# A 4x4 patch convolution moved from four 64x64 tiles of TensorE to sixteen 32x32 tiles, in bursts that fill four banks

**Trace summary.** How to read it: one execution, slowest core, us unless ns; L and a number is a source line. 1 busy time by engine, 2 the same in 40 slices (tenths; PEclk the granted TensorE clock), 3 DMA queues, 4 the chain that set the end, 5 groups by cost and what they waited for, 6 DMA issues and landing times.

```text
span 320.3 us, 6901 instructions; the slowest of 8 cores (318.3 to 320.3 us)
## 1 busy us (share of the span) xinstructions
PE 258.5 (81%) x3112; PEld 122.2 (38%) x3112; DVE 168.0 (52%) x243; ACT 178.6 (56%) x167; POOL 1.9 (1%) x6
## 2 busy tenths in 40 slices
PE   0200002799999999999999999999999999999973
PEld 0000002433334444444444444444444444444453
DVE  0687989803444554444444444444445555555455
ACT  1300000078776667777766777777776677776620
POOL 0100000000000000000000000000000000000000
PEclk9999999999999999999999999999999999999989
DMA  7999999600000144892284129312921481157127
GB/s 182 307 334 340 346 342 311 242 2 0 2 2 0 68 140 134 209 315 112 78 203 198 68 71 261 134 65 87 276 101 65 107 289 68 65 122 277 68 113 282
DMA packets 12125, 51.13 MB, mean 160 GB/s; under 512 B 1344, under 2 KB 1344, under 8 KB 10176
## 3 DMA queue, kind: packets, MB, share of 16 engines
q1 hardware_dynamic: 11952, 50.34, 48.8%
q10 hardware_dynamic: 144, 0.36, 0.4%
HBM read 33.91 MB, written 16.78 MB: 158 GB/s over the span
## 4 chain that ended last, share of the span: by engine, by line
PE 77%; DMA 16%; DVE 3%; issue 1%; ACT 1%; DVEq 0%; SPq 0%; POOLq 0%
PE hps L359 34%; PE yps L372 32%; DMA image<-x 16%; PE zps L395 7%; PE zps L372 2%; DVE stats L323 1%; PE hps L395 1%; DVE image L302 1%; DVE image L310 0%; ACT hid L221 0%; DVE image L295 0%; SPq L172 0%; ACT ysb L235 0%; DVE members L269 0%; POOLq L84 0%
## 5 line engine op out<-in xcount | busy, mean ns | idle before, releaser
L221 ACT ACTIVATE hid<-hps,small 128x1024 f32<-128x1024 f32 x128 | 142.6, 1115 | 116.0 <-PE hps L359 116.0
L359 PE MATMUL hps<-image,small 64*64 64x512 f32 x1024 | 135.5, 589 | 0.8 <-DVE image L295 0.5
L302 DVE STREAM_TRANSPOSE image<-ysb 128x512 f32<-128x512 f32 x64 | 62.5, 1048 | 128.8 <-ACT ysb L231 126.4
L372 PE MATMUL yps<-hid,small 64*64 64x512 f32 x960 | 127.0, 589 | 0.0
L372 PEld LDWEIGHTS yps<-hid,small 64*64 64x64 f32 x960 | 39.7, 133 | 63.5 <-issue 62.8
L359 PEld LDWEIGHTS hps<-image,small 64*64 64x64 f32 x1024 | 42.5, 133 | 52.6 <-issue 50.6
L323 DVE BATCH_NORM_STATS2 stats<-image 128x6 f32<-128x512 f32 x64 | 39.3, 680 | 15.7 <-DMA image<-x 15.7
L406 PE MATMUL hps<-wconv 128*64 128x128 f32 x38 | 6.3, 329 | 42.3 <-DMA image<-x 40.6
L395 PEld LDWEIGHTS zps<-image,wconv 64*64 64x64 f32 x928 | 29.2, 133 | 14.1 <-issue 14.1
L231 ACT ACTIVATE ysb<-yps,small 128x1024 f32<-128x1024 f32 x29 | 32.1, 1107 | 0.1
L395 PE MATMUL zps<-image,wconv 64*64 64x128 f32 x928 | 31.3, 269 | 0.0
(11 more groups left out here) (29 smaller groups left out, 18.4 us busy)
## 6 DMA issues: line engine op xcount, KB each, us to landing
image<-x SPq DMA_DIRECT2D x15, 1024.0 KB, 12.5
image<-xo SPq DMA_DIRECT2D x24, 512.0 KB, 9.3
out<-image SPq DMA_DIRECT2D x23, 512.0 KB, 3.2
sums<-xo SPq DMA_DIRECT2D x8, 512.0 KB, 8.5
out<-sums SPq DMA_DIRECT2D x8, 512.0 KB, 3.8
image<-x SPq DMA_DIRECT2D x1, 512.0 KB, 11.4
image<-x SPq DMA_DIRECT2D x2, 256.0 KB, 7.9
out<-image SPq DMA_DIRECT2D x2, 256.0 KB, 3.0
```

Source lines behind the costliest of these rows:

```text
L221: nc.scalar.activation(hid[:, u % KEPT], hps[:, u % 2], ACT.Gelu, bias=b1[:, u % SETS:u % SETS + 1]).then_inc(gelu_done, 1)
L302: V.transpose(turned(TWO * j + a), ysb[:, j % 2, a]).then_inc(transposed, 1)
L359: last = T.matmul(hps[there, u % 2, i], w1[own, s * C:(s + 1) * C], image[own, TWO * j + a], start=True, stop=True)
L372: last = T.matmul(y[own, h], w2[there, s], hid[there, u % KEPT, i], start=s == 0, stop=s == SETS - 1)
```

**Old kernel.**

| What | Value |
|---|---|
| time, median of 3 runs | 323.62 us (323.39 to 323.62) |
| profiled execution, its own time | 322.04 us |
| span of that execution, slowest core | 320.3 us (cores 318.3 to 320.3) |
| TensorE matmul busy (PE) | 258.5 us (81%) |
| ScalarE busy (ACT) | 178.6 us (56%) |
| VectorE busy (DVE) | 168.0 us (52%) |
| chain that ended last | PE 77%, DMA 16%, DVE 3% |

**Computes.**

```python
def conv_ref(x, w1, b1, w2, b2, cweight):          # x: (8, 64, 256, 256), w1: (256, 64), w2: (64, 256)
    h = gelu(einsum('bchw,oc->bohw', x, w1) + b1, approximate=False)
    y = einsum('bchw,oc->bohw', h, w2) + b2
    y = y cut into 4x4 patches                      # every channel on its own from here
    y = irfft2(rfft2(y) * cweight)                  # a circular 4x4 convolution of each patch, weights by channel
    return y put back to (b, c, H, W)

m, s = mean and variance over pairs of channels     # group norm with 32 groups of 2 channels
out = x + conv_ref((x - m) / sqrt(s + 1e-5), ...)
```

**Modification.** Each `convolve` now works on sixteen 32x32 tiles. A row tile holds the 32 partitions of one channel of one half, a column tile one of four channel numbers, and the four row tiles write four banks: `yps` and `zps` together. Such a burst does the work of two former groups. The 64 chunks go in batches of 16, 16, 16, 8 and 8; a batch of 16 has 256 columns a matmul and 32 matmuls a burst, a batch of 8 has 128 columns and 64 matmuls a burst. There are 16 bursts: eight in every second couple from 8 to 22, six in each couple from 24 to 29, and two at the end. `mm2` of the next couple waits for the first of the two additions of a burst, while four `mm1` sets are placed around the burst and six instead of four hidden tiles are kept. The second x comes through a ring of four groups before it goes into the image.

```diff
-BATCH = 8
-Y_IN_Z = (1, 3)
-KEPT = 4
+QUARTERS = P // SQ
+BATCHES = (16, 16, 16, 8, 8)
+BURSTS = [(sum(BATCHES[:b]), chunks, cl, CW // (chunks * BLK)) for b, chunks in enumerate(BATCHES)
+          for cl in range(0, CL, QUARTERS * CW // (chunks * BLK))]
+LAST_BURST = len(BURSTS) - 1
+GROUPS = len(BURSTS) * NI
+RING = 4
+IN_RING = 16
+TWO_APART = range(8, 24, 2)
+ONE_APART = range(24, 30)
+BURST_PAIRS = (*TWO_APART, *ONE_APART)
+Y_IN_Z = (1, 3, 5, 7)
+KEPT = 6
...
-        wconv = sb("wconv", [P, CL, C])
+        wconv = sb("wconv", [P, CL, SQ])
...
+        def z_of(k, i):
+            return hps[:, i] if k == LAST_BURST - 1 else (yps, zps)[i][:]
...
 # ScalarE
+            for j in TWO_APART:
+                for u in range(SETS * j + 6, SETS * j + 12):
+                    gelu(u)
+                copy_y(j + 1)
+                for u in range(SETS * j + 12, SETS * j + 14):
+                    gelu(u)
+                copy_y(j + 2)
...
 # VectorE
             for j in range(COUPLES):
-                n = j - BATCH // TWO - 1
-                if 0 <= n:
-                    add_x(n)
                 if j + AHEAD < COUPLES:
                     normalize(j + AHEAD)
-                transpose(j)
+                transpose(j, 0)
+                if j in BURST_PAIRS:
+                    k = BURST_PAIRS.index(j)
+                    add_x(NI * k)
+                    add_x(NI * k + 1)
+                transpose(j, 1)
...
 # TensorE, mm2
+                if j > TWO_APART[0] and s == 0:
+                    pe.wait_ge(z_added, NI * (sum(pair < j for pair in BURST_PAIRS) - 1) + 1)
...
-                for j in range(GROUP):
-                    m, h = divmod(j, HALVES)
-                    for i in range(NI):
-                        l = g * GROUP + j
-                        last = T.matmul(z[h * C:(h + 1) * C, i, m * N:(m + 1) * N],
-                                        wconv[i * C:(i + 1) * C, l], channel(b, l, i), start=True, stop=True)
+                pe.wait_ge(transposed, first + chunks)
+                pe.wait_ge(ycopied, TWO * (j + 1))
...
+                for m in range(fours):
+                    for q in range(QUARTERS):
+                        l = cl + m * QUARTERS + q
+                        for row in range(QUARTERS):
+                            i, ch = divmod(row, CH)
+                            last = T.matmul(z_of(k, i)[q * SQ:(q + 1) * SQ, ch, m * n:(m + 1) * n],
+                                            wconv[row * SQ:(row + 1) * SQ, l], channel(first, chunks, l, row),
+                                            start=True, stop=True)
                 last.then_inc(z_ready, 1)
...
+            def burst(j):
+                first = SETS * j + 6
+                mm1(first)
+                mm1(first + 1)
+                convolve(BURST_PAIRS.index(j), j)
+                mm1(first + 2)
+                mm1(first + 3)
+            for j in TWO_APART:
+                burst(j)
+                u = SETS * (j + 1)
+                mm2(u)
+                mm2(u + 1)
+                mm1(u + 6)
+                mm2(u + 2)
+                mm1(u + 7)
+                mm2(u + 3)
+                mm1(u + 8)
+                mm1(u + 9)
+                for v in range(u + 4, u + 8):
+                    mm2(v)
+            for j in ONE_APART:
+                burst(j)
+                for v in range(SETS * (j + 1), SETS * (j + 2)):
+                    mm2(v)
...
+            for k in range(LAST_BURST - 1, LAST_BURST + 1):
+                convolve(k, COUPLES - 1)
```

More of the change, by code:

```diff
@@ L25 @@
 CH, CL = C // SQ, SQ
-BATCH = 8
[L27 to L35, removed]
+QUARTERS = P // SQ
[4 more added lines that the diff above has]
+GROUPS = len(BURSTS) * NI
+LAST = GROUPS - 1
+EVERY = CHUNKS // GROUPS
+RING = 4
+IN_RING = 16
+SUMS = 8
+TWO_APART = range(8, 24, 2)
+ONE_APART = range(24, 30)
+BURST_PAIRS = (*TWO_APART, *ONE_APART)
 STAT = 6
 FREQS = PATCH * (PATCH // 2 + 1) * 2 * 2
-SEL = CH * 2
+SEL = 2
 PARTS = (HID, SETS * C, SETS, 1, SEL, CL, P, POS)
@@ L76, in selections @@
 def selections():
-    _, ch, _, p = np.indices((NI, CH, POS, 2)).reshape(4, P)
-    return np.stack([(ch == a) & (p == b) for a in range(CH) for b in range(2)], axis=1)
+    p = np.indices((NI, CH, POS, 2))[-1].reshape(P)
+    return np.stack([p == b for b in range(2)], axis=1)
 def program(nc, x, xo, smalls, out):
@@ L98, in program @@
         ysb = sb("ysb", [P, 2, TWO, CW])
-        sums = sb("sums", [P, GROUPS, NI, CW])
-        wconv = sb("wconv", [P, CL, C])
+        sums = sb("sums", [P, RING, CH, CW])
+        wconv = sb("wconv", [P, CL, SQ])
         small = sb("small", [P, sum(PARTS)])
@@ L146, in turned, with channel @@
             return image[:, c].rearrange("p (l b) -> p b l", b=BLK)
-        def channel(b, l, i):
-            return image[i * C:(i + 1) * C, b * BATCH:(b + 1) * BATCH, l * BLK:(l + 1) * BLK]
+        def channel(first, chunks, l, row):
+            return image[row * SQ:(row + 1) * SQ, first:first + chunks, l * BLK:(l + 1) * BLK]
         def y_of(j):
             return zps[:] if j in Y_IN_Z else yps[:]
-        def z_of(n):
-            return (hps[:, 0], hps[:, 1], yps[:], zps[:])[n - FIRST_LAST] if n >= FIRST_LAST else zps[:]
+        def z_of(k, i):
+            return hps[:, i] if k == LAST_BURST - 1 else (yps, zps)[i][:]
         def sum_of(n):
-            b, g = divmod(n, GROUPS)
-            first = (b - 2) * BATCH + g * EVERY
-            return image[:, first:first + EVERY] if b >= 2 else sums[:, g]
+            first = (n - IN_RING) * EVERY
+            return sums[:, n % RING] if n < IN_RING else image[:, first:first + EVERY]
         block = ctx.enter_context(nc.Block())
@@ L182, in _ @@
                 load(piece)
-            for n in range(GROUPS):
+            for n in range(RING):
                 load_sums(n)
@@ L188, in _ @@
                 sp.dma_start(out[:, n], sum_of(n)).then_inc(x_out[n % SUMS], 16)
[L189 to L195, removed]
-            for i in range(NI):
-                sp.wait_ge(z_added, LAST + 1 + i)
-                sp.dma_start(out[:, LAST, i], sum_of(LAST)[:, i]).then_inc(x_out[LAST % SUMS], 16)
+                if 1 <= n <= IN_RING - RING:
+                    sp.wait_ge(x_out[(n - 1) % SUMS], 16 * ((n - 1) // SUMS + 1))
+                    load_sums(n - 1 + RING)
+                if IN_RING - SUMS <= n < GROUPS - SUMS:
+                    load_sums(n + SUMS)
+            for ch in range(CH):
+                sp.wait_ge(z_added, LAST + 1 + ch)
+                sp.dma_start(out[:, LAST, ch], sum_of(LAST)[:, ch]).then_inc(x_out[LAST % SUMS], 16)
             for k in range(SUMS):
-                sp.wait_ge(x_out[k], 16 * ((LAST + 1) // SUMS + (NI - 1 if k == LAST % SUMS else 0)))
+                sp.wait_ge(x_out[k], 16 * ((LAST + 1) // SUMS + (CH - 1 if k == LAST % SUMS else 0)))
         @block.gpsimd
@@ L245, in _ @@
             taps = zps[:, 0].rearrange("p (l o) -> p l o", o=POS)
-            places = wconv[:].rearrange("p l (a o q) -> p a q l o", a=CH, o=POS)
+            places = wconv[:].rearrange("p l (o q) -> p q l o", o=POS)
             for n in range(SEL):
-                last = nc.scalar.activation(places[:, n // 2, n % 2], taps, ACT.Copy, scale=sel[:, n:n + 1])
+                last = nc.scalar.activation(places[:, n], taps, ACT.Copy, scale=sel[:, n:n + 1])
             last.then_inc(wconv_ready, 1)
@@ L252, in _ @@
                 gelu(u)
-            for u in range(LAG, COUPLES * SETS + LAG):
-                if u < COUPLES * SETS:
-                    gelu(u)
+            for u in range(LAG, SETS * (TWO_APART[0] + 1) + LAG):
+                gelu(u)
                 j, s = divmod(u - LAG, SETS)
@@ L258, in _ @@
                     copy_y(j)
+            for j in TWO_APART:
[3 more added lines that the diff above has]
+                for u in range(SETS * j + 12, SETS * j + 14):
+                    gelu(u)
+                copy_y(j + 2)
+            for j in ONE_APART:
+                for u in range(SETS * j + 6, SETS * j + 10):
+                    gelu(u)
+                copy_y(j + 1)
+            for u in range(COUPLES * SETS - 2, COUPLES * SETS):
+                gelu(u)
+            copy_y(COUPLES - 1)
         @block.vector
@@ L296, in normalize, with transpose @@
                                     ALU.mult).then_inc(normed, 1)
[L298 to L302, removed]
+            def transpose(j, a):
+                dve.wait_ge(ycopied, TWO * j + a + 1)
+                V.transpose(turned(TWO * j + a), ysb[:, j % 2, a]).then_inc(transposed, 1)
             def add_x(n):
-                dve.wait_ge(z_ready, n + 1)
+                k, i = divmod(n, NI)
+                dve.wait_ge(z_ready, k + 1)
                 dve.wait_ge(xo_in[n % SUMS], 16 * (n // SUMS + 1))
@@ L309, in add_x @@
                 if n < LAST:
-                    V.tensor_tensor(part, z_of(n), part, ALU.add).then_inc(z_added, 1)
```

(81 more changed lines are left out.)

**Estimate beforehand.** TensorE was taken to bound the stage of the couples: 27 convolutions (23.5 us) become 14 bursts of 18.4 us, 5 us less, or 8 with quicker loads. Predicted 316.5 us, between 311 and 322.

**After the run.** Change in run time: +1.3%.

The changed kernel took 327.89 us (median of 4 runs, 326.82 to 328.40) against 323.62 us before: ratio 1.0133, 95% interval 1.0111 to 1.0155. It is slower by 4.3 us, 1.3%. The profiled execution took 328.40 us, with a span of 326.5 us on its slowest core and 321.2 us on its quickest.

A forecast was written before the change was run, and what follows sets the result against it.

The forecast's parts named there:

- What bounds the stage: Stage of the couples: TensorE bounds it, busy without a gap from 180 to 220 us; a set takes 0.86 us.
- twelve bursts at about 1.2 us: Stage of the couples: twelve bursts at about 1.2 and two at 2.0 us make 18.4 us, 5 us less.
- both seams: Changing between 64x64 and 32x32 tiles twice a burst loses overlap, estimated at 0.1 to 0.2 us each.
- the pace of the loads: Weight loads within a burst start roughly 16 ns apart, so 64 loads need 1.0 us.
- The 2.0 us of a burst with 128 loads: Bursts of batches of 8, two of them in the stage: 128 weight loads need 2.0 us.
- The tail should stay within 1 us: End of the kernel: the tail was to stay within 1 us.
- The waits look covered: Around a burst: two sets before (1.7 us) cover the copy of y, two behind the first addition; ScalarE keeps room.
- The strongest way to slower: Small-tile instructions cost 27 ns each: bursts take 27.8 us in all, 4.3 more, giving 328 us; slower had chance 0.12.

The follow-up runs named there:

- second profile: The changed kernel, unchanged, run and profiled again on a chip with the full clock: 327.24 us, ratio 1.0113 to the kernel before.
- short last bursts: Against the changed kernel, only the four bursts of the batches of 8 get 32 matmuls of 256 columns, part of the convolution left out: 322.31 us, full clock.

**Why the prediction was wrong.**

- **The outcome.** The prediction was 316.5 us, between 311 and 322; measured were 327.89 us, 4.3 us slower than before. The main cause has two parts. The small tiles saved next to nothing in the stage of the couples. And the bursts of 64 matmuls on the last two batches outran the loading of TensorE's instructions, which stopped it for about 2 us inside a burst and again inside the last one. With 32 matmuls of twice the columns in those four bursts alone (part of the convolution left out) the kernel took 322.31 us, where the changed one took 327.24 and the one before 323.13 on the same chip. Of these 4.9 us, 0.8 are shorter bursts in the stage.

- **What bounds the stage: right.** TensorE is busy without a gap until the stop, and a set (one matmul of 512 columns on each of four 64x64 tiles) keeps its 0.86 us.

- **The step that failed first: "twelve bursts at about 1.2 us".** A burst of 32 matmuls of 256 columns costs 1.59 us. With one matmul of 512 columns for each tile (part of the convolution left out) it cost 1.26: 0.86 of streaming, so sixteen tiles do stream at about the full rate, and 0.40 on top. The second round costs 0.33 more, and four rounds of 128 columns cost 1.99 in all. With 64x64 tiles in the same schedule a burst cost 1.73 us, the bare streaming, so the 0.40 us goes with the small tiles; how much of it is the change of shape, and how much the 0.1 us in which sixteen tiles start one after the other, was not separated. The prediction allowed 0.2 to 0.4 us for both seams, but for the rounds only the pace of the loads, and took the larger of pace and streaming where the two partly add up. So 27 convolutions of 0.87 us (23.5 us) became 12 x 1.59 + 2 x 1.99 = 23.1 us: 0.4 us gained where 5 to 8 were forecast.

- **The Trainium skill on the seams.** Its page TensorEngine Tiling (Array Packing), section Key Properties, says that changing the tiling mode drains TensorE. The trace agrees: the first weight loads of a burst come 0.81 us after the last of the sets and start together with its first matmuls, while between tiles of one shape the loads run ahead by 0.43 us.

- **The 2.0 us of a burst with 128 loads: right, and its consequence missed.** The prediction read the pace of loads as TensorE's own cost. It is also a demand for instructions: 256 in 2 us, against 16 in 0.86 us in the sets. The 16,384 bytes of an instruction packet came when about 100 instructions were left, 0.8 us of a burst, and work resumed 2.3 to 2.9 us after the packet's start. In 10 of 16 profiled cores of two executions TensorE stopped behind the same instruction for 1.5 to 2.1 us; in the 6 where the packet came before the burst it didn't. In the last burst all 16 stopped, two packets of instructions later. Halving the matmuls of the bursts, with transfers as before, removed the stops on all 8 cores.

- **What the stop costs the slowest core.** On the core with the longest stop, 2.1 us, the granted clock then fell from 1.00 to about half, 1.2 GHz, and two sets took 3.25 instead of 1.72 us. Between the starts of its first and last gelu that core took 243.2 us, the cores without a stop 239.4: 3.8 us that these don't pay, and the slowest core is the metric. The kernel before took 240.7 there, so the stage went from 1.3 us gained (0.4 by the convolutions, the rest not taken apart) to 2.5 lost; with 2.0 in the tail that is 4.5, close to the 4.3 measured.

- **"The tail should stay within 1 us": wrong.** From the start of the last gelu to the end of the last addition went 13.7 us on the mean of the cores (14.3 in the second profile), against 11.7 before. About 0.5 us of that is order: more sets of the second product now follow the last gelu. On the slowest core 1.3 us is VectorE waiting for the last burst, in which TensorE stopped for 1.6. Cores that ran at half the clock there stopped for 0.6 to 0.9 instead of 1.8 to 1.9 us from one instruction to the next, but their bursts took longer, and their tails were within 0.4 us of the others. With 32 matmuls a burst the tail was 12.4 us.

- **"The waits look covered": right.** The copy of y, the additions and ScalarE hold nothing up until the stop. The strongest way to slower, 328 us, hit the time, but by another road, so this is luck: it priced every small instruction at 27 ns, so a burst at 1.74 us and one of a batch of 8 at 3.5, while the trace has 1.59 and 1.99, and it had no stop and no longer tail.

- **Probably no part of it: the loads.** Statistics ended 1.9 us later in the profile after than in that of before. In six later profiles they ended at 57.8 to 58.3 us on one chip, the kernel before among them, and at 59.3 on another, in the changed kernel and the one with short last bursts alike. The kernel before was not profiled on that other chip, but the median core of each run there took 320.2 to 321.1 us, against 318.8 in its first profile, so its loads seem to have ended later there too.

**What to carry to other kernels.**

Price a smaller tile by its whole visit, not by its columns: going to the small tiles and back, and the second round of matmuls, cost here 0.40 and 0.33 us on 0.86 us of streaming. One round of 512 columns came nearest to the streaming; several such rounds in one visit were not tried. Count the instructions that a burst uses up in a microsecond beside its time, and look in the trace for a stop of TensorE that waits for nothing while an instruction packet is on its way. A stop of 2 us in the last tenth of a kernel can cost nearly twice its length when the clock falls behind it.

**What the runs showed of the hardware.**

- Sixteen 32x32 tiles streamed 512 float32 columns each in about the 0.86 us that four 64x64 tiles need for 512 columns (the second half started 0.45 us behind the first); in the first round of a burst the sixteen started within 0.1 us (206.99 to 207.09).
- TensorE's instructions come in packets of 16,384 bytes, one for about 256 instructions, as the Trainium skill says (Runtime: NRT & Kernel Launch, section Instruction fetch mechanics). The same section says: "The cost of crossing a 16 KiB boundary is one DMA tail-bump, mostly hidden." It was hidden at 32 matmuls a burst (1.59 us on every core). In the first burst of 64 it was hidden too (1.99 us on every core); in the second it was not on 10 of 16 cores (1.5 to 2.1 us), nor on any in the last (0.4 to 1.9 us).
- Whether the packet is early or late differs from core to core in one execution (the 5748th to the 5906th instruction): it started 0.2 to 0.5 us after the block ahead of it was begun on the six cores without a stop, and 2.9 to 3.0 us after on the ten with one. What makes it late was not tried.
- Two pauses of 2.1 us were followed by 1.2 GHz for about 3 us; pauses of 1.5 to 1.8 us left the sets behind them at 0.86 us.
